# Sending the spread row of relative destination numbers one group earlier in a graph network's message passes

### What does this kernel compute?

```python
h = x
for _ in range(2):
    edge_feat = concatenate([h[src], h[dst]])
    messages = relu(edge_feat @ msg_W1 + msg_b1) @ msg_W2 + msg_b2
    att = sigmoid(relu(edge_feat @ att_W1 + att_b1) @ att_W2 + att_b2)
    aggregated = segment_sum(messages * att, dst, num_nodes)
    new_h = relu(concatenate([h, aggregated]) @ upd_W1 + upd_b1) @ upd_W2 + upd_b2
    h = new_h + h + global_repr
x = layernorm(x + h)
# then the attention layer over the same edges, and layernorm(x + ...)
```

### What does the change do?

SyncE's step for group g sends the indices of g and then the spread row of g + 1 (before: of g). It waits for the comparison that frees that buffer, the one of group g - 1 (before: g - 2). The spread rows of groups 0 and 1 are sent ahead of everything else at the start of a pass; step 0 sends none, step 1 sends that of group 2, and the last step sends none. Order and waits of the other transfers are as they were.

```diff
--- before.py
+++ after.py
@@ -379,17 +379,21 @@
                 sp.wait_ge(rel_out, (p + 1) * 16)
                 sp.nop(nofuse=True)
 
-                def step(g, u, n):
+                def spread(g, u, n):
+                    if n is not None:
+                        sp.wait_ge(pick_ready[u], n)
+                        sp.nop(nofuse=True)
+                    sp.dma_start(rel_row[:, u, :], rel_tab[bass.ds(g, 1), :].broadcast_to([3 * WIN, TG * P])
+                                 ).then_inc(rel_ld[u], 16)
+
+                def step(g, u, n, ahead):
                     if n is not None:
                         for q in range(PAIRS):
                             sp.wait_ge(gathered[u][q], n * 32)
                             sp.nop(nofuse=True)
                     sp.dma_start(idx_st[:, u, :], idx[bass.ds(g * P, P), :]).then_inc(idx_ld[u], 16)
-                    if n is not None:
-                        sp.wait_ge(pick_ready[u], n)
-                        sp.nop(nofuse=True)
-                    sp.dma_start(rel_row[:, u, :], rel_tab[bass.ds(g, 1), :].broadcast_to([3 * WIN, TG * P])
-                                 ).then_inc(rel_ld[u], 16)
+                    if ahead is not None:
+                        spread(g + 1, 1 - u, ahead)
                     at_row = window(sp, g)
                     if n is not None:
                         sp.wait_ge(picked[u][PAIRS - 1], n)
@@ -398,12 +402,18 @@
                         sp.dma_start(bwin[k * WIN:(k + 1) * WIN, u, :],
                                      B_tab[bass.ds(at_row, WIN), k * 2 * D:(k + 1) * 2 * D]).then_inc(win_ld[u], 16)
 
-                step(0, 0, None)
-                step(1, 1, None)
-                with sp.Fori(1, BODIES) as j:
+                def both(j, more):
                     for u in range(2):
-                        step(2 * j + u, u, p * BODIES + j)
+                        step(2 * j + u, u, p * BODIES + j, p * BODIES + j + u if u == 0 or more else None)
                         store_counts(l, p, 2 * j + u - 2, u)
+
+                spread(0, 0, None)
+                spread(1, 1, None)
+                step(0, 0, None, None)
+                step(1, 1, None, p * BODIES + 1)
+                with sp.Fori(1, BODIES - 1) as j:
+                    both(j, True)
+                both(BODIES - 1, False)
                 for u in range(2):
                     store_counts(l, p, NG - 2 + u, u)
```

### What did one profiled run look like?

How to read it: one execution, slowest core, us unless ns; L and a number is a source line. 1 busy time by engine, 2 the same in 40 slices (tenths; PEclk the granted TensorE clock), 3 DMA queues, 4 the chain that set the end, 5 groups by cost and what they waited for, 6 DMA issues and landing times.

```text
span 2916.4 us, 51416 instructions
## 1 busy us (share of the span) xinstructions
PE 1981.2 (68%) x9382; PEld 1211.3 (42%) x9382; DVE 2112.0 (72%) x7954; ACT 997.0 (34%) x2818; POOL 1857.6 (64%) x1661
## 2 busy tenths in 40 slices
PE   3566666666776666667766676676667777767666
PEld 1233334333443333234433343344344455555555
DVE  4677777777777777577777777777777556677775
ACT  1333333333333333333333333333333222333233
POOL 5477777777777776177777777777777334454443
PEclk8777777777667777976777767767876888888888
DMA  2555555555554554355555555555555112111120
GB/s 81 162 151 149 146 149 149 152 149 147 145 153 143 149 146 130 130 147 153 154 152 148 151 152 149 152 152 154 150 149 144 49 48 82 65 73 71 63 89 30
DMA packets 219101, 372.50 MB, mean 128 GB/s; under 512 B 71182, under 2 KB 139634, under 8 KB 215922
## 3 DMA queue, kind: packets, MB, share of 16 engines
q0 software_dynamic: 75264, 205.62, 25.2%
q1 hardware_dynamic: 143783, 166.23, 17.7%
HBM read 313.28 MB, written 58.39 MB: 127 GB/s over the span
## 4 chain that ended last, share of the span: by engine, by line
DMA 27%; DVE 21%; issue 14%; ACT 13%; PE 12%; SPq 8%; DVEq 3%; POOL 2%; ACTq 1%; POOLq 0%
DMA rel_row<-rel_tab 25%; ACT arena L638 7%; DVE junk L914 5%; PE psum_main L1344 5%; DVE arena L897 4%; SPq L372 3%; DVE arena L1076 3%; SPq L387 3%; ACT csb L627 2%; DVEq L288 2%; DVE arena L1100 2%; PE scat L1369 2%; ACT arena L633 2%; PE psum_main L1358 2%; ACT arena L703 1%
## 5 line engine op out<-in xcount | busy, mean ns | idle before, releaser
L543 POOL DMA_INDIRECT arena<-A_tab,idx_st x1568 | 1520.9, 970 | 610.6 <-issue 473.9
L1209 PE MATMUL psum_main<-bwin,oht 126*128 126x256 bf16 x1568 | 362.3, 335 | 637.8 <-DVE arena L897 310.9
L1220 PE MATMUL scat<-arena,oh 128*42 128x129 f32 x3136 | 697.8, 404 | 20.9 <-ACT arena L638 20.4
L1220 PEld LDWEIGHTS scat<-arena,oh 128*42 128x42 f32 x3136 | 519.3, 180 | 201.5 <-issue 159.4
L897 DVE TENSOR_TENSOR arena<-arena,psum_main 128x512 f32<-128x512 f32 x784 | 531.6, 678 | 17.4 <-DMA arena<-A_tab,idx_st 17.4
L638 ACT ACTIVATE arena<-arena 128x128 f32<-128x128 f32 x1568 | 501.0, 391 | 36.2
L579 POOL TENSOR_SCALAR arena<-arena 125x896 bf16<-125x896 f32 (+1 forms) x50 | 279.0, 5594 | 350.1 <-DMA arena<-C_tab 350.1
L1209 PEld LDWEIGHTS psum_main<-bwin,oht 126*128 126x128 bf16 x1568 | 105.4, 104 | 831.3 <-DVE arena L897 486.0
L633 ACT ACTIVATE arena<-lg,attb 128x4 f32<-128x4 f32 x392 | 117.9, 301 | 910.1 <-DVE junk L914 910.1
L937 DVE TENSOR_SCALAR arena<-iota_c,keys 128x392 bf16<-128x392 bf16 x1176 | 398.2, 339 | 0.0
L914 DVE SCALAR_TENSOR_TENSOR junk<-arena,psum_main 128x128 bf16<-128x128 f32 x1568 | 382.3, 280 | 6.9
(11 more groups left out here) (203 smaller groups left out, 1799.0 us busy)
## 6 DMA issues: line engine op xcount, KB each, us to landing
rel_row<-rel_tab SPq DMA_DIRECT2D x196, 252.0 KB
C_tab<-csb SPq DMA_DIRECT2D x196, 196.0 KB
arena<-C_tab SPq DMA_DIRECT2D x25, 1531.2 KB
arena<-A_tab,idx_st POOLq DMA_INDIRECT x1568
bwin<-B_tab SPq DMA_DIRECT2D x588, 21.0 KB
B_tab<-arena SPq DMA_DIRECT2D x52, 192.0 KB, 1.9
A_tab<-arena SPq DMA_DIRECT2D x52, 128.0 KB, 1.7
idx_st<-in_idx SPq DMA_DIRECT2D x196, 4.0 KB
```

What stands on the lines that cost most here:

```text
L543: gp.indirect_dma_start(arow[:, u, t, :], None, A_tab, bass.IndirectOffsetOnAxis(ap=idx_st[:, u, t:t + 1], axis=0)).then_inc(gathered[u][t ...
L1209: ins = mm(bank[q][:, place:place + 2 * D], oht[:, u, t * P:(t + 1) * P], bwin[:, u, :], start=True, stop=True)
L1220: ins = mm(scat[u][0:WIN, 0:D + 1], oh[:, u, t, :], relu[:, u, t, :], start=(t == 0), stop=(t == TG - 1))
```

### How fast was the old version?

| | before |
|---|---|
| time, median of 3 runs | 2907.0 us (2905.54 to 2914.24) |
| the profiled execution | 2918.23 us, span 2916.4 us |
| PE, DVE, ACT, POOL busy, share of the span | 68%, 72%, 34%, 64% |
| DVE idle before L903, released by DMA rel_row<-rel_tab | 283.8 us over 196 groups |
| share of the chain that ended last in DMA rel_row<-rel_tab | 25% |
| from 300 to 500 us: POOL busy | 146.37 us, 151 gathers |
| from 300 to 500 us: DVE busy | 150.18 us |
| one load of rel_row | 252.0 KB |

### Faster or slower?

The edit hardly moved the run time (-0.25%).

| | before | after |
|---|---|---|
| time, median of 10 runs each | 2911.02 us | 2903.38 us (2898.46 to 2908.07) |
| ratio to the kernel before | 1 | 0.9975, 95% interval 0.9965 to 0.9986 |
| span of the profiled execution | 2916.4 us | 2905.4 us |
| GpSimd busy in the gathers | 1520.9 us, mean 970 ns | 1563.0 us, mean 997 ns |
| VectorE idle for the spread row | 283.8 us, 190 times | 12.4 us, twice: at the start of each pass |

The kernel is 0.25% faster, about 8 us where 60 were forecast. The functions of the rest of the kernel are the same; lines behind the change lie ten further down, so L553 is the gather, L907 the addition, L913 the comparison of the spread row (`pick_hot`), L917 the one-hot matrix of the sums (`scatter_hot`), L946 and L947 the comparisons of the counts.

The account below looks back on a forecast made before the run. The prediction took GpSimd's gathers, 10.2 us per group, as the floor once VectorE's loop no longer waited for the spread row. Sum: 2907 - 64 + 8 - 4 = 2847 us; it predicted 2848 us, between 2825 and 2890 us.

Parts of the forecast that it names:

- VectorE would stop waiting for the spread row: In the message passes: VectorE's wait for the spread row, 283.8 us in all, should nearly vanish.
- not all of it could be won: In the message passes: GpSimd's gathers set a floor, so only its wait for late-sent indices comes back.
- forecast: 64 us: GpSimd's wait for indices, both passes after 150 us: 103.4 us less 39.18 us before the second pass's first gather.
- a gather would go on costing what it did: GpSimd's gathers: 0.95 to 0.97 us each and 0.30 us ahead, so 10.2 us per group are the floor.
- The strongest counter-case: VectorE without pauses stretches gathers from 0.97 to about 1.03 us: 94 us more, about 2941 us; chance of slower 0.06.
- The start of a pass: First index load of each pass follows two spread loads: about 4 us more per pass, 8 in all.
- its end: End of each pass: VectorE follows the gathers more closely, about 2 us shorter, 4 us in the sum.

### Why was the prediction wrong: the floor that it counted on moved up?

**That VectorE would stop waiting for the spread row: right.** Its 283.8 us before the comparison of the row fell to 12.4 us, two waits at the starts of the passes, and the row has left the chain of waits, where it had 25% of the span.

**That not all of it could be won, since GpSimd's gathers are the next bound: right.** GpSimd's waits for indices inside the passes, 61.5 us beyond the ordinary 0.30 us ahead of a gather, went to nothing (forecast: 64 us). The 283.8 us were never the size of the prize. That the two sizes lie so close is in part luck: 58 x 0.30 = 17 us of the 64 were the ordinary time ahead of gathers, and 15 us of the real waits stood in the trace's row "issue", which the forecast left out.

**That a gather would go on costing what it did, 8 x 1.27 = 10.2 us per group: wrong, and this step sank the forecast.** A gather took 997 ns instead of 970 ns, 1563.0 instead of 1520.9 us in all, so 42.1 of the 61.5 us were spent again, and a group took 10.42 us where 10.2 were forecast. The main cause is VectorE: a gather that starts inside certain of its instructions takes longer, and with the change more gathers do. Gathers that started 0.1 to 0.3 us into the 0.50 us instruction that makes the one-hot matrix of the sums (`scatter_hot`) took 1.110 us in the kernel before and 1.130 us in the kernel after; those that started just ahead of it took 0.95 us in both. Before the change that meeting came 78 times in 196 groups, after it 161 times. This instruction is one of three places: of the 42 us it brought 17, the comparison of the spread row (`pick_hot`) 15 and the twelve comparisons of the edge counts 11. Three runs show the cause, and the trace shows how the change brought it about:

- With only that instruction moved behind two dots, the same work in another order, the eighth gather of a group fell from 1.10 to 0.95 us and the changed kernel took 2875.32 instead of 2903.38 us.
- With all one-hot comparisons of VectorE cut to two columns, and every load and gather left, each gather took 946 ns and the kernel 2827.98 us.
- With the spread loads cut from 252 KB to 2 KB and the window loads to one row in 42, each gather still took 997 ns and the kernel 2898.98 us, so SyncE's transfers, which coincide with the same gathers, are not it.
- In the changed kernel the position is the same in nearly every group (the first gather of a group starts 3.03 to 3.04 us after the comparison of the spread row in half of them), as VectorE waits for gathered rows in all 196 groups, where before it did in 9: 228.4 us instead of 17.4 us. While VectorE's pace was set by its own loop, it drifted against the gathers and met them in bad and good positions: the seventh gather of a group began between 5.5 and 8.1 us after the latest comparison of a spread row in eight of ten groups, and in the changed kernel 0.20 to 0.23 us after it in 149 of 196.

That VectorE's waiting for the rows is what holds the position was read from the traces and not tested alone. The Trainium skill, page "SBUF — State Buffer", section "Who interferes with whom", says that VectorE and GpSimd share one pair of SBUF ports, that a `tensor_scalar` in a two-port mode keeps GpSimd off it while it runs, and a `tensor_tensor` with both inputs in SBUF keeps off GpSimd's reads. The traces agree in that a gather beginning inside `pick_hot` (a `tensor_scalar`) or `scatter_hot` (a `tensor_tensor`) 0.1 to 0.3 us after its start takes 0.13 to 0.18 us longer; they don't show the port itself, nor the mode of `pick_hot`. By the page the one that comes second blocks fully. The gathers bear this out: all 465 that began inside `pick_hot` or `scatter_hot` in the two kernels and took over 0.97 us ended 0.81 to 0.82 us after that instruction did. The other way round it holds in part: `scatter_hot` took 0.50 us also when a gather had begun first, but `pick_hot` was held too. In the kernel before, the 22 that began 0.48 to 0.68 us after a gather took 0.71 down to 0.52 us instead of 0.49 us, as this one did:

```profile
1295.71 0.95 POOL L543 DMA_INDIRECT arena<-A_tab,idx_st  x1 [0.30 <-issue]
1296.19 0.71 DVE L903 TENSOR_SCALAR oht<-rel_row,node 126x1024 bf16<-126x1024 bf16 x1 [1.01 <-DMA rel_row<-rel_tab]
```

**The strongest counter-case, that VectorE stretches the gathers, was the right mechanism in part, and had its size wrong.** It blamed a VectorE without pauses and put the gather at 1.03 us, 94 us more, at a time of 2941 us and a small chance. VectorE still pauses, 228.4 us for gathered rows alone; what counts is where in its instructions a gather begins. The gather came to 0.997 us, 42 us more. It should have been a term of the sum, not the far end: in the kernel before the mean of 970 ns already stood above the median of 946 ns, which is 1568 x 0.024 = 38 us of stretched gathers, and the question what makes some of them long was not asked.

**The start of a pass was forecast to cost 8 us in all, its end to gain 4 us: the first was too large, the second wrong.** The first pass's first gather came 1.8 us later. In the second pass the wait before it grew from 39.18 to 41.51 us, 2.3 us. From the last gather's start to GpSimd's next work (the clearing of the sums, the attention's masks) it took 1.7 and 1.3 us longer, not 2 us less each: VectorE had followed the last gathers of a pass closely before the change too, its last addition beginning 4.2 us after the last gather in both passes, and 4.2 and 4.9 us after it with the change. The sum from the traces: -61.5 + 42.1 + 1.8 + 2.3 + 1.7 + 1.3 = -12.3 us, beside spans of 2916.4 and 2905.4 us, 11.0 us apart.

**What the early row is worth.** The kernel before, with nothing but the one-hot matrix of the sums moved behind the dots, took 2870.67 us (0.9848 to 0.9893 of the kernel before); the changed kernel with the same move took 2875.32 us (0.9859 to 0.9906). That move shortens VectorE's loop, in the kernel before it alone cuts GpSimd's waits from 61.5 to 18.1 us, and then nothing measurable is left for the early row. That the shorter loop is what cuts the waits is read from the order of the steps; no run shortened the loop in another way.

### What carries over to other kernels?

When a wait is taken from an engine that isn't the slowest, look up which engine will set the pace next, and don't take the duration of its instructions as fixed: if their mean stands above their median, sort the long ones by what another engine does at their start. Here the chain that no longer waited for its own loop fell into step with the bounding engine, and the position in which it did repeated in group after group; moving one instruction behind two others was worth 28 us, where the removal of 271 us of waiting was worth 8. Idle time that a change frees must be followed to the bounding engine: here 61.5 us of 283.8.

### What did the runs show of the hardware that was not expected?

An indirect gather of 128 rows of 1 KB occupies GpSimd for 0.946 us and needs 0.30 us ahead of it, when no comparison of VectorE meets it; SyncE's loads change nothing (997 ns with 166.23 MB and with 103.67 MB on SyncE's queue, in the same position against VectorE). `scatter_hot`, the instruction that makes the one-hot matrix of the sums, starting 0.15 to 0.22 us after the gather began left it at 0.95 us, while a gather that began 0.19 us after `scatter_hot` did took 1.13 us. The gather is held until VectorE's instruction has ended and then needs another 0.81 to 0.82 us. `scatter_hot` itself took 0.50 us either way; `pick_hot`, the comparison of the spread row, took up to 0.71 instead of 0.49 us when it began about 0.5 us after a gather, so the price of a meeting can fall on either. VectorE's dots and additions, which read one operand from SBUF and one from PSUM, stretched nothing: 376 gathers began inside a dot of the kernel after and 261 inside an addition of the kernel before, and both took 0.945 us in the mean.
